# Post-norm transformer layer in fp32: another destination for the unread output of the second norm's statistics

**Trace summary.** The page is one execution under the profiler, slowest core; times in us unless marked ns, Lnnn a source line. Parts: engine busy times, 40 slices in busy tenths (PEclk is TensorE's granted clock), DMA queues, the critical chain, the costliest instruction groups (busy, mean ns, idle before and its releaser), DMA issues.

```text
span 995.0 us, 20531 instructions
## 1 busy us (share of the span) xinstructions
PE 967.9 (97%) x6002; PEld 871.3 (88%) x6002; DVE 866.8 (87%) x2003; ACT 638.8 (64%) x1575; POOL 829.2 (83%) x1034
## 2 busy tenths in 40 slices
PE   8899999999999999999999999999999999999996
PEld 7788898989888898998989899898988989889885
DVE  7978988988888888998888898898898898899985
ACT  3656676676657667666666666666665766777753
POOL 5988889798888989799798888979888798887753
PEclk9999999999999999999999999999999999999999
DMA  8123244342532433333342424423243242233300
GB/s 314 43 86 128 81 142 129 102 133 75 156 116 83 145 103 121 128 105 110 116 154 79 133 88 121 150 91 128 85 152 115 91 144 79 88 106 107 107 17 22
DMA packets 116112, 111.27 MB, mean 112 GB/s; under 512 B 12576, under 2 KB 93728, under 8 KB 114080
## 3 DMA queue, kind: packets, MB, share of 16 engines
q1 hardware_dynamic: 115312, 108.91, 34.1%
q10 hardware_dynamic: 688, 1.05, 0.3%
HBM read 69.53 MB, written 40.37 MB: 110 GB/s over the span
## 4 chain that ended last, share of the span: by engine, by line
POOL 30%; PE 29%; DVE 17%; issue 16%; ACT 4%; DMA 2%; SPq 0%; POOLq 0%; ACTq 0%; DVEq 0%
POOL prob L2315 5%; POOL h L2200 5%; PE ps_g L608 4%; PE ps_g L609 4%; PE ps_g L610 4%; POOL xv L2200 3%; POOL xt_l L2229 3%; PE ps_oy L608 3%; DVE rot_a L1607 3%; PE ps_oy L610 3%; PE ps_oy L609 3%; POOL rot_a L2213 3%; POOL pt_l L2287 2%; POOL rs L2274 2%; DVE turned L1702 2%
## 5 line engine op out<-in xcount | busy, mean ns | idle before, releaser
L2200 POOL TENSOR_TENSOR h<-h,hsc 128x704 f32<-128x704 f32 x126 | 168.6, 1338 | 45.5 <-DVE h L1676 26.5
L2315 POOL TENSOR_TENSOR prob<-prob,decay_t 128x512 f32<-128x512 f32 x128 | 164.8, 1300 | 1.9 <-ACT prob L1200 1.9
L608 PE MATMUL ps_oy<-v_h,pt_h 128*128 128x256 f32 x512 | 149.7, 292 | 2.0 <-POOL pt_l L2287 1.5
L608 PE MATMUL ps_g<-wgu_h,xqt_h 128*128 128x480 f32 (+1 forms) x380 | 148.7, 391 | 2.0 <-DVE xqt_l L1731 0.9
L609 PE MATMUL ps_oy<-v_l,pt_h 128*128 128x256 f32 x512 | 144.7, 283 | 0.0
L610 PE MATMUL ps_oy<-v_h,pt_l 128*128 128x256 f32 x512 | 144.5, 282 | 0.0
L610 PE MATMUL ps_g<-wgu_h,xqt_l 128*128 128x480 f32 (+1 forms) x380 | 142.5, 375 | 0.0
L609 PE MATMUL ps_g<-wgu_l,xqt_h 128*128 128x480 f32 (+1 forms) x380 | 142.3, 374 | 0.0
L608 PEld LDWEIGHTS ps_oy<-v_h,pt_h 128*128 128x128 f32 x512 | 97.6, 191 | 6.4 <-DVE pt_l L1712 3.1
L608 PE MATMUL ps_s<-k_h,q_h 128*128 128x512 f32 x256 | 102.9, 402 | 0.0
L1683 DVE TENSOR_TENSOR ht_l<-ps_t,ht_h 128x512 fp32r<-128x512 f32 x126 | 58.3, 486 | 50.8 <-ACT ht_h L1258 50.7
(11 more groups left out here) (277 smaller groups left out, 3102.3 us busy)
## 6 DMA issues: line engine op xcount, KB each, us to landing
parking<-turned SPq DMA_DIRECT2D x122, 256.0 KB, 2.1
landing<-parking SPq DMA_DIRECT2D x488, 64.0 KB, 2.0
rope_t<-rope SPq DMA_DIRECT2D x15, 1024.0 KB, 5.2
xres<-x SPq DMA_DIRECT2D x64, 128.0 KB, 2.1
out<-yout SPq DMA_DIRECT2D x63, 128.0 KB, 2.0
xin<-x_t SPq DMA_DIRECT2D x14, 512.0 KB, 4.0
first_rope<-rope SPq DMA_DIRECT2D x2, 512.0 KB, 8.2
decay_t<-decay SPq DMA_DIRECT2D x1, 960.0 KB, 12.1
```

The lines of the kernel that those rows point to most:

```text
L608: pe.matmul(dst, a_h, b_h, start=(start and i == 0), stop=False)
L2200: return tt(blocks(dst), blocks(src), sc[:, which, at:at + n].unsqueeze(2).to_broadcast([P, n, QB]), ALU.mult)
L2315: tt(prob[:, keys], prob[:, keys], decay_t[:, lo:lo + CW], ALU.mult).then_inc(decayed, 1)
```

**Timings so far.**

- median of 3 runs: 996.42 us (993.7 to 997.01)
- the profiled execution: 996.81 us, span 995.0 us
- TensorE busy: 967.9 us (97%)
- VectorE busy: 866.8 us (87%)
- GpSimd busy: 829.2 us (83%)
- ScalarE busy: 638.8 us (64%)
- out<-yout store, issue to landing, median: 2.0 us, 63 times

**Reference program.**

```python
def _layernorm(x, axis=-1, eps=1e-05):
    m = jnp.mean(x, axis=axis, keepdims=True)
    v = jnp.var(x, axis=axis, keepdims=True)
    return (x - m) / jnp.sqrt(v + eps)
...
    B, L, H = X.shape                      # 8, 1024, 256
    D = _get_D(L)                          # 0.9 ** |n - m|
    Q = _xpos(X @ W_Q)
    K = _xpos(X @ W_K, downscale=True)
    V = X @ W_V
    scores = jnp.einsum('bqd,bkd->bqk', Q, K)
    p_attn = jax.nn.softmax(scores, axis=-1)
    p_attn = p_attn * D[None, :, :]
    return jnp.einsum('bqk,bkv->bqv', p_attn, V)
...
    gate = fp4_linear(x, w_gate)           # w_gate, w_up: 704 x 256
    y = fp4_linear(x, w_up)
    h = jax.nn.silu(gate) * y
    return fp4_linear(h, w_down)           # w_down: 256 x 704
...
    x = _layernorm(x + _L0_attn_ref(x, L0_attn_W_Q, L0_attn_W_K, L0_attn_W_V), axis=-1)
    x = _layernorm(x + _L0_ffn_ref(x, L0_ffn_w_gate, L0_ffn_w_up, L0_ffn_w_down), axis=-1)
```

**Patch.** The mean and the squares of the second norm write their unread output to slot i % 4 of x1, which holds nothing that is still read, instead of to yout. The wait for the store moves from the mean to the output, the only writer of yout that is left. Beside that the lists of all engines are written out for each position j in the sequence; the operations and their order in each position stay as they were. The core of the diff:

```diff
@@ -1229,16 +1318,15 @@
                 if live(i):
 
                     wait(act, r2_done, i + 1)
-                    wait(act, out_stored, 16 * i)
                     wait(act, nb2_done, i)
-                    nc.scalar.activation(yout[:], r2[:], ACT.Identity, scale=-1.0 / D,
+                    nc.scalar.activation(x1[:, i % 4, :], r2[:], ACT.Identity, scale=-1.0 / D,
                                          accum_out=nm2[:]).then_inc(nm2_done, 1)
 
             def r2_squares(i):
                 if live(i):
 
                     wait(act, nm2_done, i + 1)
-                    nc.scalar.activation(yout[:], r2[:], ACT.Square, bias=nm2[:, 0:1],
+                    nc.scalar.activation(x1[:, i % 4, :], r2[:], ACT.Square, bias=nm2[:, 0:1],
                                          accum_out=sq2[:]).then_inc(sq2_done, 1)
 
             def output(i):
@@ -1246,6 +1334,7 @@
 
                     wait(act, sq2_done, i + 1)
                     wait(act, nb2_done, i + 1)
+                    wait(act, out_stored, 16 * i)
                     nc.scalar.activation(yout[:], r2[:], ACT.Identity, bias=nb2[:, 0:1],
                                          scale=rs2[:, 0:1]).then_inc(y2_done, 1)
...
             def step(s):
                 now, one, two, three, four, five, six = (s - lag for lag in range(7))
+                j = s % NT
                 rot, turned, c_v, c_x = rotation(s), rotation(s - 1), values_chunk(s), split_chunk(s)
-                if rot is not None:
+                if s // NT == NB - 1 and j > 0:
+                    output(six)
...
+                elif j == 0:
                     output(six)
                     landed_copied(two)
                     landed_high(two, 1)
...
```

More of the change, by code:

```diff
@@ L564, in step @@
                     land(one, 1)
-                elif s % NT == 3:
+                elif j == 2:
+                    park(one, 0)
+                    load_x(s)
+                    store(six)
+                    land(one, 0)
+                    park(one, 1)
+                    land(one, 1)
+                    load_residual(one)
+                elif j == 3:
                     store(six)
@@ L571, in step @@
                     load_residual(one)
+                elif j == 4:
+                    park(one, 0)
+                    load_x(s)
+                    store(six)
+                    land(one, 0)
+                    park(one, 1)
+                    land(one, 1)
+                    load_residual(one)
+                elif j == 5:
+                    store(six)
+                    load_rope(s)
+                    park(one, 0)
+                    park(one, 1)
+                    load_residual(one)
+                    land(one, 0)
+                    land(one, 1)
+                elif j == 6:
+                    park(one, 0)
+                    load_x(s)
+                    store(six)
+                    land(one, 0)
+                    park(one, 1)
+                    land(one, 1)
+                    load_residual(one)
                 else:
                     store(six)
-                    load_rope(s)
                     park(one, 0)
@@ L918, in projected @@
                         pe.wait_ge(vl_done, c_v - 1)
-                if rot is not None:
+                if s // NT == NB - 1 and j > 0:
+                    scores(now, 0)
+                    down(five)
+                    values_product_first(two)
+                    values_product_second(two)
+                    x1_transposes(three)
+                    scores(now, 1)
+                    projected()
+                    gate_up(three, 0)
+                    gate_up(three, 1)
+                    h_transposes(four, 0)
+                    h_transposes(four, 1)
+                    gate_up(three, 2)
+                elif j == 0:
                     scores(now, 0)
@@ L933, in step @@
                     gate_up(three, 2)
-                elif c_v is not None and rotation_is_urgent(s):
+                elif j == 1:
                     scores(now, 0)
+                    down(five)
+                    values_product_first(two)
+                    values_product_second(two)
+                    x1_transposes(three)
                     scores(now, 1)
+                    projected()
+                    gate_up(three, 0)
+                    gate_up(three, 1)
+                    h_transposes(four, 0)
+                    h_transposes(four, 1)
+                    gate_up(three, 2)
+                elif j == 2:
+                    scores(now, 0)
                     down(five)
                     projection()
+                    scores(now, 1)
                     values_product_first(two)
@@ L961, in step @@
                     gate_up(three, 2)
-                elif s // NT == NB - 1:
+                elif j == 4:
+                    scores(now, 0)
+                    down(five)
+                    projection()
+                    scores(now, 1)
+                    values_product_first(two)
+                    x1_transposes(three)
+                    values_product_second(two)
+                    projected()
+                    gate_up(three, 0)
+                    gate_up(three, 1)
+                    h_transposes(four, 0)
+                    h_transposes(four, 1)
+                    gate_up(three, 2)
+                elif j == 5:
                     scores(now, 0)
@@ L974, in step @@
                     gate_up(three, 2)
+                elif j == 6:
+                    scores(now, 0)
+                    down(five)
+                    projection()
+                    scores(now, 1)
+                    values_product_first(two)
+                    x1_transposes(three)
+                    values_product_second(two)
+                    projected()
+                    gate_up(three, 0)
+                    gate_up(three, 1)
+                    h_transposes(four, 0)
+                    h_transposes(four, 1)
+                    gate_up(three, 2)
                 else:
                     scores(now, 0)
+                    scores(now, 1)
                     down(five)
+                    projection()
                     values_product_first(two)
+                    x1_transposes(three)
                     values_product_second(two)
-                    x1_transposes(three)
-                    scores(now, 1)
                     projected()
@@ L1328, in step @@
                 now, one, two, three, four, five, six = (s - lag for lag in range(7))
+                j = s % NT
                 rot, turned, c_v, c_x = rotation(s), rotation(s - 1), values_chunk(s), split_chunk(s)
-                if rot is not None:
+                if s // NT == NB - 1 and j > 0:
+                    output(six)
+                    landed_copied(two)
+                    landed_high(two, 1)
+                    x_magnitude(three)
+                    h_magnitude(four)
+                    r2_mean(five)
+                    x1_high(three)
+                    r2_squares(five)
+                    r1_mean(two)
+                    if turned is not None:
+                        rotated_high(*turned)
+                    r1_squares(two)
+                    tanh(three, 0)
+                    exponential(now)
+                    tanh(three, 1)
+                    h_high(four, 0)
+                    h_high(four, 1)
+                    first_norm(two)
+                    tanh(three, 2)
+                    landed_high(one, 0)
+                elif j == 0:
                     output(six)
@@ L1348, in step @@
                     first_norm(two)
-                elif c_v is not None and rotation_is_urgent(s):
+                elif j == 1:
+                    output(six)
                     landed_high(two, 1)
+                    new_x_high(c_x)
+                    landed_copied(two)
+                    x_magnitude(three)
+                    r2_mean(five)
+                    rotated_high(*turned)
+                    h_magnitude(four)
+                    x1_high(three)
+                    r2_squares(five)
+                    r1_mean(two)
+                    r1_squares(two)
+                    tanh(three, 0)
+                    exponential(now)
+                    tanh(three, 1)
+                    h_high(four, 0)
+                    h_high(four, 1)
+                    landed_high(one, 0)
+                    tanh(three, 2)
+                    first_norm(two)
+                elif j == 2:
                     output(six)
                     landed_copied(two)
-                    rotated_high(*turned)
+                    landed_high(two, 1)
                     x_magnitude(three)
-                    new_values_high(c_v, 0)
+                    r2_mean(five)
                     h_magnitude(four)
-                    new_values_high(c_v, 1)
-                    r2_mean(five)
+                    r2_squares(five)
                     x1_high(three)
```

(311 more changed lines are left out.)

44 lines of the change are left out of this document (23 added, 21 removed).

**After the run.** The edit hardly moved the run time (-0.25%).

The changed kernel takes 994.49 us against 996.6 us (medians of 20 runs each); the ratio is 0.9975 with a 95% interval of 0.9967 to 0.9984. That is 2.1 us faster by the medians. The profiled execution after took 994.51 us with a span of 992.7 us, against 996.81 and 995.0 us. The instructions of every engine stand in the same order as before; what differs is the destination of ScalarE's two statistics passes and where it waits for the store. The time of the unchanged kernel was taken again beside each later run and lay between 995.21 and 996.6 us, so kernels are best compared by their ratios.

The account below looks back on a forecast made before the run. The prediction took TensorE to bound the kernel where the change acts. Gains of 1.4 us by the gate matmuls and 1.2 us by GpSimd summed to 2.6 us out of 996.4, giving 993.8 us, range 988.5 to 997.8 us.

Parts of the forecast that it names:

- TensorE as the bound: From 100 to 950 us TensorE is busy 840.98 of 850 us, so at most 9 us of visible idle time lie there.
- Most of the wait is off the path: ScalarE's mean of the second norm waits 34.3 us in 18 tiles for the store; most of it costs no time.
- The gate path: At the gate matmuls after ScalarE's wait, TensorE loses about 0.1 us per tile; times 18 that is 1.4 us.
- The path by GpSimd: GpSimd's 17.3 us behind the squares makes TensorE wait 5.1 us before transposes of xv; half is 2.5 us, counted as 1.2.
- The other side: ScalarE freed earlier shifts engines and transfers; transposes wait 0.1 us more in some 40 tiles, about 1000.4 us; slower: chance 0.11.

**Why the prediction had nearly the right sum from two wrong terms.**

The forecast was 993.8 us, 2.6 us faster, in a range of 988.5 to 997.8 us. Measured were 994.49 against 996.6 us, ratio 0.9975 (0.9967 to 0.9984).

**Main cause.** The gain is the removed wait of ScalarE for the store of the tile before. It reaches TensorE because ScalarE works in order: behind the mean stand the magnitude of h and the high part of x1. VectorE needs that magnitude for its step on h, makes the low part of x1 from the high part right behind that step, and the gate matmuls wait for the low part. With this one wait put back into the changed kernel the time was that of the kernel before, ratio 0.9998 (0.9989 to 1.0007). With the wait made longer (store issued later, 99.1 us of waiting instead of 34.3 us) the kernel before took 1039.69 us, ratio 1.0441, and late starts of gate matmuls grew by 40.2 us, where the profiled span grew by 40.5 us; the changed kernel with the same late store took 994.2 us. A late start is counted here by how much further a matmul starts behind its neighbour than such pairs usually do.

**TensorE as the bound, with at most 9 us of idle time in sight.** TensorE is the bound. But the busy time is no count of what can be won. It fell by 0.4 us between 100 and 950 us (840.98 to 840.57 us) while the late starts of gate matmuls fell by 2.9 us, since matmuls overlap. Late starts of gate matmuls and of the transposes of xv, the scaled x1, made 20.4 us together in the kernel before, more than the 9 us of idle time. That the gain stayed under 9 us does not confirm the bound.

**Most of the wait is off the path.** Right. Of 34.3 us of waiting 2.1 us were in the time. Without the store wait ScalarE waited 29.9 us more for two other inputs, GpSimd's h and TensorE's transposes of xv. In the tile with the longest store wait, 3.42 us, these two made 2.48 us after the change: a late mean costs nothing as long as ScalarE would have stood still for them.

**The gate path, 0.1 us in each of 18 tiles, 1.4 us.** The path was right and the term too small by half: late starts of gate matmuls fell by 2.9 us (8.91 to 6.05 us). The 0.1 us was read from one tile whose wait of 2.98 us did little harm and was multiplied by the number of tiles. The loss is not the same in each. Nine of the 18 tiles lost nothing to speak of, four lost 2.1 us together, and the length of the wait does not tell which: where it was 3.42 us, the way from the transposes to the first gate matmul was 0.55 us longer than after (2.21 against 1.66 us), two tiles with waits of 0.7 us lost 0.5 us each, and tiles with 2.7 us lost nothing.

**The path by GpSimd, 1.2 us.** Wrong. GpSimd's wait for the squares did not shrink (17.3 us in 10 tiles before, 17.0 us in 10 after), nor did TensorE's wait for xv (5.1 and 5.9 us), and the late starts of the transposes of xv rose from 11.51 to 11.92 us. The prediction took three totals with the same engines in them for one chain. In 17 of the 18 tiles with a store wait GpSimd came to the statistics late from its own work, 0.27 us or more after the squares were done; all but 0.2 us of the 17 us of waits lie in the last steps, from 870 us on, where only one tile waited for the store. The opposite direction does exist: with ScalarE's magnitude of h and high part of x1 placed ahead of the mean, in the kernel before, the squares came later, GpSimd waited for them in 36 tiles, and the late starts of the transposes rose by 2.8 us while those of the gate matmuls fell by 1.9 us; the kernel took 997.23 us (ratio 1.0019). With the change on top it took 997.17 us (1.0014); as only 2.5 us of store wait were left in that order, this equality does not by itself tell the two paths apart.

**Sum.** 1.4 + 1.2 us came near 2.1 us by luck: a right term with half of its true size and a term for a path that gave nothing added up to it. What the traces show between 100 and 950 us is 2.9 us from the gates, less 0.4 us at the transposes of xv, and a projection that came 0.9 us later once; 0.5 us more of the difference between these two executions arose before 100 us. The last three are of one pair of executions, and whether the change causes them is open. The run with the wait put back has the same 11.93 us at the transposes as the changed kernel has, 11.92 us, so those 0.4 us do not seem to come from the wait.

**The other side.** The feared drift of the engines against each other, 0.1 us more at some 40 transposes, did not come; it gave back 0.4 us at most. Something like it came where an order was changed: with the magnitude of h and the high part of x1 ahead of the mean the late starts of the transposes rose by 2.8 us, and the kernel was slower though the wait was gone.

**What to carry to other kernels.**

A throwaway output needs a home that nothing waits for: here a buffer that a store still reads made an engine wait 34.3 us, and a slot whose last reader had finished made the wait vanish without an added buffer. The cost of such a wait lies in what stands behind it in the engine's own list, once the wait is longer than the engine would stand still for its next inputs anyway; read it from several tiles, by starts, since one tile and the engine totals both mislead. And before two totals are joined into one path, see on the timeline that they are of the same tiles.

**What the runs showed of the hardware.**

A wait of one engine turned into time more steeply than was expected: 34.3 us of waiting cost about 2 us, and 64.8 us more cost 44 us. By the totals of the traces some 30 of the 34.3 us, but only some 48 of the 99.1 us, were covered by ScalarE's own waits for GpSimd's h and TensorE's transposes of xv. The place of one 128 KB store in the issue order decided it: issued first in the step the mean waited 0.7 us in all, behind a parking transfer and, in two steps of eight, a 512 KB load 34.3 us, and four landing transfers further behind 99.1 us.
